# Rotary attention with batched norm powers, and with the rotation products on VectorE

## The diff under test

In sublayer "a" the lags of all stages but the statistics grow by eight, and the mean and variance of a tile go to `mv_all`, which has room for all tiles. GpSimd makes the norm powers of eight tiles at once (`powers`, which the experts' sublayer "m" already had). It no longer adds the constant to the head norms and no longer forms the cosine product; VectorE does both, just ahead of its reciprocal and of its sine products. The waits of the sublayers behind count the powers accordingly.

```diff
@@ -124,7 +124,7 @@
 
     cross_lags = dict(ln=0, xn=1, f1=2, qk=3, v=4, kbd=4, s=5, pt=6, pv=7, o=8, out=9, resid=9)
     subs = {
-        "a": Sublayer("a", ROPE_SIGNALS, dict(ln=0, xn=1, f1=2, raw=3, sums=3, pow=4, units=5, v=5, qk=6, kbd=7, s=7, pv=8, o=9, resid=10)),
+        "a": Sublayer("a", ROPE_SIGNALS, dict(ln=0, xn=9, f1=10, raw=11, sums=11, pow=12, units=13, v=13, qk=14, kbd=15, s=15, pv=16, o=17, resid=18)),
         "b": Sublayer("b", SHIFT_SIGNALS + ["power", "diag"], cross_lags, tiles, cross=True, before="a"),
         "c": Sublayer("c", LN_SIGNALS + ["past", "mixed", "rk", "gate", "relu", "k_act", "v", "gated", "resid"],
                       dict(ln=0, xn=2, f1=3, mix=4, rk=5, v=7, gated=8), before="b"),
@@ -297,6 +297,10 @@
         def outs(u, T):
 
             return QK_OUT * T if u.name == "a" else T + (QK_OUT - 1) * tiles
+
+        def powers_of(u, T):
+
+            return T - tiles + batches if u.name in "bde" else T
 
         def exps_of(u, T):
 
@@ -522,7 +526,7 @@
                     T = t + u.base
                     pool.wait_ge(s["stats"], T + 1)
                     pool.tensor_tensor(veps[:, k:k + 1], mv[:, k, 1:2], eps[:, 0:1], ALU.add).then_inc(s["rstd_self"], 1)
-                    pool.wait_ge(s["rstd_self"], T + 1)
+                    pool.wait_ge(s["rstd_self"], powers_of(u, T) + 1)
                     if u.name == "b":
 
                         if isinstance(t, int) and t == 0:
@@ -535,7 +539,7 @@
 
                 def scale_rows(t, k, q):
                     T = t + u.base
-                    pool.wait_ge(s["rstd"], T + 1)
+                    pool.wait_ge(s["rstd"], powers_of(u, T) + 1)
                     at_least(pool, s["xpose"], T - 3)
                     pool.tensor_scalar(xn[:, k, :], tile_of(t), mv[:, k, 0:1], rstd[:, k:k + 1], ALU.subtract, ALU.mult).then_inc(s["xn"], 1)
 
@@ -558,15 +562,6 @@
                     T = t + u.base
                     pool.wait_ge(s["qk_ss"], t + 1)
                     pool.tensor_tensor(root[:, k, :], ss[:, k, :], half[:, 1:1 + H + KV], ALU.pow).then_inc(s["qk_root"], 1)
-                    pool.wait_ge(s["qk_root"], t + 1)
-                    pool.tensor_tensor(root[:, k, :], root[:, k, :], eps[:, 1:], ALU.add).then_inc(s["qk_norm"], 1)
-
-                def rope_straight(t, k, q):
-                    pool.wait_ge(s["qk_unit"], t + 1)
-                    at_least(pool, s["qk_rot"], 2 * t - 2)
-                    n = H + KV
-                    pool.tensor_tensor(rot1[:, k % 2, :].rearrange("p (h d) -> p h d", d=DH), unit[:, k % 2, :].rearrange("p (h d) -> p h d", d=DH),
-                                       rope_sb[:, 0:DH].unsqueeze(1).broadcast_to([P, n, DH]), ALU.mult).then_inc(s["rope"], 1)
 
                 def k_square(t, k, q):
                     T = t + u.base
@@ -582,9 +577,15 @@
                 def powers(n):
                     at = slice(n * BATCH, (n + 1) * BATCH)
                     pool.wait_ge(s["stats"], (n + 1) * BATCH)
+                    if u.name == "m" and n == 0:
+                        pool.wait_ge(shared["xn"], 4 * tiles)
                     pool.tensor_tensor(veps_all[:, at], mv_all[:, at, 1], eps[:, 0:1].broadcast_to([P, BATCH]), ALU.add).then_inc(s["rstd_self"], 1)
                     pool.wait_ge(s["rstd_self"], n + 1)
                     pool.tensor_tensor(rstd_all[:, at], veps_all[:, at], half[:, 0:1].broadcast_to([P, BATCH]), ALU.pow).then_inc(s["rstd"], 1)
+
+                def batch_powers(t, k, q):
+                    if t % BATCH == BATCH - 1:
+                        powers(t // BATCH)
 
                 def spread_out(t, k, q):
 
@@ -604,7 +605,7 @@
                     pool.indirect_dma_start(y_tok, bass.IndirectOffsetOnAxis(ap=y_to[:, n:n + 1], axis=0), y_sb[:, k, :], None).then_inc(y_st[k], 16)
 
                 if name == "a":
-                    stages = [(qk_power, L["pow"]), (rope_straight, L["units"]), (norm_power, L["ln"])]
+                    stages = [(qk_power, L["pow"]), (batch_powers, L["ln"])]
                 elif name == "c":
                     pool.wait_ge(shared["scores"], 2 * tiles)
                     split_biases()
@@ -998,14 +999,16 @@
                         dve.wait_ge(s["stats_self"], T + 1)
                     if u.name in "bde":
                         at_least(dve, s["xn"], T - 3)
-                    dve.bn_aggr(mv[:, k, :], st[:, k, :]).then_inc(s["stats"], 1)
+                    dve.bn_aggr(mv_all[:, t, :] if u.name == "a" else mv[:, k, :], st[:, k, :]).then_inc(s["stats"], 1)
 
                 def normalize(t, k, q):
                     T = t + u.base
-                    dve.wait_ge(s["rstd"], T + 1)
-                    if not isinstance(t, int):
-                        dve.wait_ge(s["stats_self"], T + L["xn"] + 1)
                     at_least(dve, s["xpose"], T - 3)
+                    if u.name == "a":
+                        dve.wait_ge(s["rstd"], t // BATCH + 1)
+                        dve.tensor_scalar(xn[:, k, :], tile_of(t), mv_all[:, t, 0:1], rstd_all[:, t:t + 1], ALU.subtract, ALU.mult).then_inc(s["xn"], 1)
+                        return
+                    dve.wait_ge(s["rstd"], powers_of(u, T) + 1)
                     dve.tensor_scalar(xn[:, k, :], tile_of(t), mv[:, k, 0:1], rstd[:, k:k + 1], ALU.subtract, ALU.mult).then_inc(s["xn"], 1)
 
                 def qk_sums(t, k, q):
@@ -1016,6 +1019,8 @@
 
                 def qk_units(t, k, q):
                     T = t + u.base
+                    dve.wait_ge(s["qk_root"], t + 1)
+                    dve.tensor_tensor(root[:, k, :], root[:, k, :], eps[:, 1:], ALU.add).then_inc(s["qk_norm"], 1)
                     dve.wait_ge(s["qk_norm"], t + 1)
                     dve.reciprocal(inv[:, k, :], root[:, k, :]).then_inc(s["qk_inv"], 1)
                     dve.wait_ge(s["qk_inv"], t + 1)
@@ -1024,10 +1029,12 @@
                                       raw[:, k, :].rearrange("p (h d) -> p h d", d=DH),
                                       inv[:, k, :].unsqueeze(2).broadcast_to([P, H + KV, DH]), ALU.mult).then_inc(s["qk_unit"], 1)
 
-                def rope_halves(t, k, q):
+                def rope_products(t, k, q):
                     dve.wait_ge(s["qk_unit"], t + 1)
                     at_least(dve, s["qk_rot"], 2 * t - 2)
                     n, hd = H + KV, DH // 2
+                    dve.tensor_tensor(rot1[:, k % 2, :].rearrange("p (h d) -> p h d", d=DH), unit[:, k % 2, :].rearrange("p (h d) -> p h d", d=DH),
+                                      rope_sb[:, 0:DH].unsqueeze(1).broadcast_to([P, n, DH]), ALU.mult).then_inc(s["rope"], 1)
                     un = unit[:, k % 2, :].rearrange("p (h d) -> p h d", d=DH)
                     r2 = rot2[:, k % 2, :].rearrange("p (h d) -> p h d", d=DH)
                     sin = rope_sb[:, DH:2 * DH].unsqueeze(1)
@@ -1116,7 +1123,7 @@
                     pipeline(dve, [(gated, L["gated"]), (mix, L["mix"])] + norm, tiles)
                     continue
                 if name == "a":
-                    stages = [(spread, L["kbd"]), (residual, L["resid"]), (heads, L["o"]), (qk_units, L["units"]), (rope_halves, L["units"])] + \
+                    stages = [(spread, L["kbd"]), (residual, L["resid"]), (heads, L["o"]), (qk_units, L["units"]), (rope_products, L["units"])] + \
                              norm + [(qk_sums, L["sums"]), (rotate, L["units"])]
                 else:
                     if name == "d":
```

## What the kernel has to compute

```python
q = q / (jnp.linalg.norm(q, axis=-1, keepdims=True) + EPS)
k = k / (jnp.linalg.norm(k, axis=-1, keepdims=True) + EPS)
q = q * cos + _rotate_half(q) * sin
k = k * cos + _rotate_half(k) * sin
k = jnp.repeat(k, n_rep, axis=1)
v = jnp.repeat(v, n_rep, axis=1)
scores = jnp.einsum('bhqd,bhkd->bhqk', q, k) * scale
scores = jnp.where(mask[None, None], scores, -jnp.inf)
attn = jax.nn.softmax(scores, axis=-1)
y = jnp.einsum('bhqk,bhkd->bhqd', attn, v)
...
x = x + _L0_attn_ref(_layernorm(x, axis=-1), ...)
```

## The kernel as it stood

| | |
|---|---|
| time, median of 3 (lowest to highest) | 2085.27 us (2084.1 to 2086.78) |
| profiled execution, its own time | 2085.28 us |
| its span in the profile | 2083.5 us |
| mean granted TensorE clock | 0.922 |
| busy: TensorE, its weight loads | 1679.0 us (81%), 1436.0 us (69%) |
| busy: VectorE | 1520.7 us (73%) |
| busy: ScalarE | 1285.5 us (62%) |
| busy: GpSimd | 1440.6 us (69%) |

### Its profile

How to read it: one execution, slowest core, us unless ns; L and a number is a source line. 1 busy time by engine, 2 the same in 40 slices (tenths; PEclk the granted TensorE clock), 3 DMA queues, 4 the chain that set the end, 5 groups by cost and what they waited for, 6 DMA issues and landing times.

```text
span 2083.5 us, 65939 instructions
## 1 busy us (share of the span) xinstructions
PE 1679.0 (81%) x21973; PEld 1436.0 (69%) x22036; DVE 1520.7 (73%) x4033; ACT 1285.5 (62%) x4062; POOL 1440.6 (69%) x2001
## 2 busy tenths in 40 slices
PE   3888888799999766899999799997222399999990
PEld 3777777678888554666666588886211399999990
DVE  3666666578888796788887588887542488888886
ACT  3777777556666586888887477774222366666650
POOL 7999999577777475888887566662788555555550
PEclk9999999999999997999999899998555699999995
DMA  9950000000000001666666100000111111111118
GB/s 337 384 205 2 2 2 2 7 17 18 18 19 18 2 2 52 201 207 204 204 208 207 37 19 19 19 19 4 43 47 50 43 49 51 49 49 51 50 43 246
DMA packets 115464, 167.14 MB, mean 80 GB/s; under 512 B 14466, under 2 KB 73411, under 8 KB 114883
## 3 DMA queue, kind: packets, MB, share of 16 engines
q1 hardware_dynamic: 106690, 145.35, 22.8%
q0 software_dynamic: 8448, 17.58, 2.5%
HBM read 72.39 MB, written 90.49 MB: 78 GB/s over the span
## 4 chain that ended last, share of the span: by engine, by line
PE 37%; POOL 10%; DVE 6%; issue 4%; DMA 2%; ACT 1%; SPq 0%; POOLq 0%; DVEq 0%; ACTq 0%
PE bank L1150 12%; PE bank L1158 6%; POOL sorted_rows L596 6%; PE bank L1285 5%; PE bank L1299 5%; POOL arena L554 3%; DVE arena L1056 3%; PE bank L1242 2%; PE bank L1201 2%; DVE mx L1061 2%; PE bank L1317 1%; DMA arena<-y_tok 1%; PE bank L1215 1%; PE bank L1273 1%; PE bank L1138 1%
## 5 line engine op out<-in xcount | busy, mean ns | idle before, releaser
L724 ACT ACTIVATE arena<-bank 128x512 f32<-128x512 f32 x384 | 230.5, 600 | 194.7 <-PE bank L1285 194.4
L1299 PE MATMUL bank<-v,arena 128*64 128x64 f32 x8192 | 295.0, 225 | 0.0
L1299 PEld LDWEIGHTS bank<-v,arena 128*64 128x64 f32 x8192 | 259.6, 138 | 39.1 <-issue 30.6
L1150 PE MATMUL bank<-xn,arena 128*128 128x128 f32 x2176 | 268.1, 277 | 1.0 <-ACT arena L769 1.0
L1285 PE MATMUL bank<-w_sb,arena 128*128 128x128 f32 x1536 | 244.9, 282 | 24.7 <-POOL arena L554 19.3
L560 POOL TENSOR_TENSOR root<-ss,half 128x20 f32<-128x20 f32 x64 | 262.3, 4098 | 0.0
L1150 PEld LDWEIGHTS bank<-xn,arena 128*128 128x128 f32 x2176 | 256.5, 194 | 1.2 <-issue 1.2
L1285 PEld LDWEIGHTS bank<-w_sb,arena 128*128 128x128 f32 x1536 | 165.7, 142 | 99.9 <-POOL arena L554 47.8
L694 ACT COPY v<-bank 64x64 f32<-64x64 f32 x1024 | 216.1, 211 | 20.0
L454 POOL TENSOR_TENSOR arena<-kT,headmask_sb 128x512 f32<-128x512 f32 x192 | 199.6, 1040 | 10.7 <-ACT kT L678 5.8
L604 POOL DMA_INDIRECT y_tok<-o_sb,y_to x136 | 171.8, 1263 | 23.7 <-DVE y_to L929 18.9
(11 more groups left out here) (189 smaller groups left out, 4480.6 us busy)
## 6 DMA issues: line engine op xcount, KB each, us to landing
sorted_rows<-arena SPq DMA_DIRECT2D x5, 6864.0 KB, 49.7
pos_dram<-arena SPq DMA_DIRECT2D x64, 512.0 KB, 2.9
arena<-pos_dram SPq DMA_DIRECT2D x128, 256.0 KB, 4.2
arena<-sorted_rows SPq DMA_DIRECT2D x136, 66.0 KB, 1.8
ctx_sb<-in_ctx_in SPq DMA_DIRECT2D x128, 64.0 KB, 1.8
arena<-y_tok SPq DMA_DIRECT2D x32, 256.0 KB, 4.0
w_sb<-in_w SPq DMA_DIRECT2D x3, 2048.0 KB, 14.6
out<-x_sb SPq DMA_DIRECT2D x16, 256.0 KB, 3.5
```

The costliest lines, as they stand in the source:

```text
L724: act.activation(pT[:, k % 2, half * HALF:(half + 1) * HALF], bank[:, 7, :], ACT.Exp, scale=SCALE).then_inc(s["pT_out"], 1)
L1150: mm = pe.matmul(bank[:, 1 + 2 * (k % 2) + n, c * P:(c + 1) * P], w_now[:, k % 2, n, c * P:(c + 1) * P], rows_T[:, k, :], start=True, stop ...
L1299: mm = pe.matmul(half_rows(pv_ps, b)[:, g * PVW:g * PVW + PVN], pT[:, k % 2, g * P + b * S:g * P + (b + 1) * S], v2[:, k, b * PVB + g * PV ...
```

## Forecast, written ahead of the run

GpSimd bounds rotary attention at 5.84 us per step, then TensorE at 4.95: 64 steps save 57 us, less about 5 for the later start and 1 to 2 for the first power, leaving 50. Forecast 2036 us, range 2022 to 2054.

## Measured

Faster: a run takes 2.7% less time than it did.

The changed kernel takes 2028.79 us (median of 4, 2026.83 to 2030.16), the kernel before 2086.03 us in the same comparison: a ratio of 0.9726, 95% interval 0.9714 to 0.9738, or 57.2 us less.

The account below looks back on a forecast made before the run.

Parts of the forecast that it names:

- GpSimd sets the step, at 5.84 us: In rotary attention before the change, GpSimd sets the pace: its 20-column power starts every 5.84 us, while VectorE waits 1.80 us.
- the power takes 4.16 us by itself: In rotary attention, GpSimd's 20-column power was counted as 4.16 us of work in each 5.84 us step.
- all three parts of the change count by their durations: Taking the addition, cosine product and per-tile norm power from GpSimd leaves 4.16 us plus 0.2 us per step for batched powers.
- VectorE would need 4.67 us: VectorE's rotary-attention step: 4.04 us of present work plus 0.30 for the addition and 0.33 for the product.
- GpSimd would need 4.4 us: GpSimd's rotary-attention step after the change: the 4.16 us power plus 0.2 us for an eight-column power every eighth tile.
- TensorE would be the next limit at 4.82 us, 4.95 with some waiting for ScalarE: In rotary attention, TensorE without its 0.32 and 0.70 us VectorE waits needs 4.82 us; mutual ScalarE waiting makes it 4.95.
- the later start costs about 5 us and a longer first power 1 to 2: Rotary attention's pipeline starts eight statistics-only steps later, costing about 5 us; its longer first power costs 1 to 2 us.
- a fall of TensorE's clock is unlikely: Loss case in rotary attention: half clock makes TensorE's 4.82 us up to 9.6, about 2330 us total; slower given 0.03.
- the gain carries to the end: After rotary attention, last power and last residual stay six steps apart, so the next sublayer starts as before, keeping the gain.

## Review

### Why the prediction was right, and which of its steps were not

The main cause: before, GpSimd's queue set the step of the rotary attention at 5.84 us, of which 0.6 us were a wait in its power, blocked by VectorE's spread of the keys over the heads. Moving the cosine product to VectorE shortened the queue and ended that wait, so that a ring between ScalarE and TensorE, which wait for each other once per step, took over at 4.88 us; this one part of the change alone gives the whole gain (2026.3 us). From the first key spread of the sublayer to the last, that is 359.5 us before and 304.6 after, 54.9 of the 57.2 us won; the start gave 2.1 us more.

- **That GpSimd sets the step, at 5.84 us: right.** Merely putting its norm power ahead of its cosine product, with no work taken away, moved the time from 2086.5 to 2052.4 us.
- **That the power takes 4.16 us by itself: wrong.** It takes about 3.5 us, and 0.6 us were a wait: VectorE's spread of the keys, with two inputs in SBUF, had started 0.46 us ahead of it. With the order of these two stages changed, the power started 0.50 us ahead of the spread and took 3.54 us. The Trainium skill, in "SBUF — State Buffer", section "Who interferes with whom", says that a VectorE instruction with two SBUF inputs contends with a GpSimd instruction that reads SBUF, since they share a read interface. The trace agrees: 4.16 against 3.54 us for the same instruction. No run here varied the number of inputs.
- **That all three parts of the change count by their durations: wrong.** With the cosine product alone moved to VectorE the kernel took 2026.3 us, no more than the full change (2028.8). Moving it takes 0.48 us off GpSimd's queue, and the next power no longer starts under the spread, which is worth another 0.6. The rest then fits into a step of 4.87 us. The norm powers in batches alone gave 2037.9 us, but behind the product's move they and the moved addition added nothing measurable.
- **That VectorE would need 4.67 us: too high.** The addition takes 0.20 us to the start of the next instruction and the product 0.24, together 0.44 where 0.63 were forecast. With the mask matmuls and half of the value copies left out, and all of VectorE's work kept, the steps took 4.39 us, so VectorE needs no more than that.
- **That GpSimd would need 4.4 us: too low for the records.** Its power grew to 4.84 us in most steps, since it now starts as soon as the sums are there, 0.24 us ahead of the spread. That cost nothing: with a multiplication in the power's place the step stayed 4.88 us (2025.5 us).
- **That TensorE would be the next limit at 4.82 us, 4.95 with some waiting for ScalarE: near in size, wrong in kind.** Without the two mask matmuls per tile, which need some 0.4 us of TensorE, the time stayed (2027.3 us). The limit is a ring: ScalarE's copies and exponential from the copy of the transposed rows to that of the head outputs (4.19 us), then TensorE's output projection and the next transpose, which stands behind it in TensorE's order (0.69 us). With the mask left out as well as 0.46 us of ScalarE's copies in this ring, the step fell to 4.39 us and the time to 2001.9. So ScalarE's part of the ring is shown by a run; TensorE's part is read from the trace and was not shortened by itself. That 4.95 came so near to 4.88 is luck: neither TensorE's sum nor GpSimd's is what sets it.
- **That the later start costs about 5 us and a longer first power 1 to 2: mis-sized.** The first spread came at 35.4 us instead of 37.5, 2.1 us earlier. Up to the first normalized tile the forecast held (22.65 us instead of 18.84), but then the normalized tiles come one behind the other, and no rotation sum waits for a cosine product behind a power, which before cost VectorE 3.28 us at the first tile alone. So the start was mis-sized by 8 to 9 us. The steps gave 54.9 us where 57 were forecast: most took 4.88 us and not 4.95, but the last five gave nothing, as they had been short before too, without norm powers (21.0 us together, 22.2 after). Together that is about the difference between the 50 us forecast and the 57 measured.
- **That a fall of TensorE's clock is unlikely: right.** With TensorE busy for 250.00 of 250.00 us in this sublayer the granted clock was 1.00, its level of 2.4 GHz.
- **That the gain carries to the end: right.** 56.9 us were won at the first maximum of the next sublayer and 57.2 us at the last maximum of the fifth.

### What to carry to other kernels

A GpSimd duration in a trace can hold a wait for VectorE: compare the same instruction at places where VectorE's long two-input instruction stands differently beside it, before the duration goes into a sum. Where it is blocked, another order of GpSimd's stages can be the cure: here it gave 34 us without moving any work, and moving one product of 0.5 us to VectorE gave 60. And when several engines come out close in a sum, look for a ring between two of them in their program orders: work taken away outside the ring, even from TensorE, which was busy all the time, gave nothing here.

### What was not expected of the hardware

VectorE's spread (128x1024, two inputs in SBUF) held up GpSimd even when it started later: by 0.24 us for the multiplication of 0.22 us, which then took 1.54 us, and for most of the powers (4.84 instead of 3.52 us). When it started 0.49 us behind the power, the power took 3.54 us. A blocked power ends about 3.4 us behind the end of the spread, whether the spread had started 0.46 us ahead of it (4.16 - 0.76 = 3.40) or 0.24 us behind it (4.84 - 1.46 = 3.38): as if it did nearly all of its work after the spread. The spread itself did not suffer: its median was 1217 ns in the changed kernel, where a power was almost always running, and 1216 ns with the multiplication. The Trainium skill, in "SBUF — State Buffer", section "SBUF: two separate sides", says of a VectorE instruction with two SBUF inputs and a GpSimd instruction that reads SBUF that whichever starts first gets the shared port pair for its whole instruction, and the other fully blocks. By the starts in the profile the measurement differs: a power of 3.5 us that had started first did not hold VectorE, and with a lead of only 0.24 us it was held itself. At which moment a GpSimd instruction reads SBUF the profile does not show, and why the bound lies between 0.24 and 0.49 us was not tried.
